# An mLSTM attention and a quantised FFN on one core: products with 128 columns, differences over 32 rows, maxima by transposition

### What does this kernel compute?

```python
log_f = log_sigmoid(fg)
pcs = pad(cumsum(log_f, -1), one zero in front)
log_D = where(tril, pcs[..., 1:, None] - pcs[..., None, 1:], -inf) + ig[..., None, :]
max_log_D = max(log_D, -1)
D = exp(log_D - max_log_D)
C = (q @ k.T) / sqrt(dh) * D
normalizer = maximum(abs(sum(C, -1)), exp(-max_log_D))
hst = (C / (normalizer + eps)) @ v
x = x + layernorm_per_head(hst) * (1 + ln_weight)
x = x + ffn(layernorm(x))          # batch-wide scales
```

### Which lines change?

The inner product's moving operand goes from 65 to 128 columns: it reads on into the neighbouring head's or chunk's values, the results of the four heads lie 128 columns apart in the PSUM bank, and only the first 65 of each are read. The differences run over all 32 rows of a head's group instead of two (the other rows of one operand are zero). The running maximum is turned by a transposition of 98 rows in place of a product with a selection matrix of 4 columns. The first product of the cumulative sum gets 128 columns and the product that spreads the chunk ends gets 96, both padded with zero columns. Three buffers grow by some columns, which GpSimd fills once at the start.

```diff
-        ctx = [at.take(NC, KH, HP * VA) for _ in range(3)]
+        ctx_flat = [at.take(NC * KH * HP * VA + P - VA + 1) for _ in range(3)]
+        ctx = [t[:, 0:NC * KH * HP * VA].rearrange("p (c k v) -> p c k v", c=NC, k=KH) for t in ctx_flat]
...
+        logf_wide = at.take(P)
+        logf = logf_wide[:, 0:NC * NH].rearrange("p (c n) -> p c n", n=NH)
...
+        em_wide = at.take(P)
+        em = em_wide[:, 0:NC * NH].rearrange("p (c n) -> p c n", n=NH)
...
+        MW = (NH - 1) * GZ + 2
...
+        intra_ps = psum[:, O, :].rearrange("p (n x) -> p n x", x=P)[:, :, 0:VA]
...
+                for t in (logf_wide, em_wide):
+                    pool.memset(t, 0.0)
                 for p in range(3):
+                    pool.memset(ctx_flat[p][:, NC * KH * HP * VA:], 0.0)
                     pool.memset(ctx[p][:, :, :, 0:HP * VA:HP * VA - 1], 1.0)
...
-                nc.scalar.activation(num[r % 2][:, 0].rearrange("p k v -> p (k v)"), psum[:, O, 0:NH * VA],
-                                     ACT.Copy).then_inc(s["first_num"], 1)
+                nc.scalar.activation(num[r % 2][:, 0].rearrange("p k (j v) -> p (k j) v", j=HP), intra_ps, ACT.Copy).then_inc(s["first_num"], 1)
...
-                nc.tensor.matmul(to, tri, logf, start=True, stop=False)
+                nc.tensor.matmul(psum[:, G, 2 * P:3 * P], tri, logf_wide, start=True, stop=False)
...
                 for c in range(NC):
-                    nc.tensor.matmul(psum[:, G, c * NH:(c + 1) * NH], m_rows[r % 2][:, c * P:(c + 1) * P],
-                                     hsel, start=True, stop=True)
-                nc.tensor.matmul(psum[:, G, NC * NH:2 * NC * NH], ones, em.rearrange("p c n -> p (c n)"),
+                    nc.tensor.transpose(psum[:, G, c * MW:(c + 1) * MW], m_rows[r % 2][0:MW, c * P:(c + 1) * P],
+                                        ident[0:MW, 0:MW])
+                nc.tensor.matmul(psum[:, G, NC * MW:NC * MW + 96], ones, em_wide[:, 0:96],
                                  start=True, stop=True).then_inc(s["m_nat"], 1)
...
-                        rows = slice((HP * i + j) * GZ, (HP * i + j) * GZ + 2)
+
+                        rows = slice((HP * i + j) * GZ, (HP * i + j + 1) * GZ)
...
                 for n in range(NH):
-                    last = nc.tensor.matmul(psum[:, O, n * VA:(n + 1) * VA], prob[:, n, c * P:(c + 1) * P],
-                                            ctx[r % 3][:, c, n // HP, n % HP * VA:(n % HP + 1) * VA],
-                                            start=True, stop=True)
+
+                    first = ((c * KH + n // HP) * HP + n % HP) * VA
+                    last = nc.tensor.matmul(psum[:, O, n * P:(n + 1) * P], prob[:, n, c * P:(c + 1) * P],
+                                            ctx_flat[r % 3][:, first:first + P], start=True, stop=True)
...
-                own, ends = psum[:, G, 0:NC * NH], psum[:, G, NC * NH:2 * NC * NH]
+                own = psum[:, G, 0:NC * MW].rearrange("p (c x) -> p c x", x=MW)[:, :, 1:MW:GZ]
+                ends = psum[:, G, NC * MW:NC * MW + NC * NH]
...
-                V.tensor_tensor(num[r % 2][:, c].rearrange("p k v -> p (k v)"), psum[:, O, 0:NH * VA],
-                                inter[:, c - 1].rearrange("p k v -> p (k v)"), ALU.add).then_inc(s["num_ready"], 1)
+                V.tensor_tensor(num[r % 2][:, c].rearrange("p k (j v) -> p (k j) v", j=HP), intra_ps,
+                                inter[:, c - 1].rearrange("p k (j v) -> p (k j) v", j=HP), ALU.add).then_inc(s["num_ready"], 1)
```

More of the change, by code:

```diff
@@ L123, in attention_ffn @@
         g_row = at.take(P)
-        nabs, e_f, l_f, logf = (at.take(NC, NH) for _ in range(4))
+        nabs, e_f, l_f = (at.take(NC, NH) for _ in range(3))
+        logf_wide = at.take(P)
+        logf = logf_wide[:, 0:NC * NH].rearrange("p (c n) -> p c n", n=NH)
         f_sb = [at.take(NC, NH) for _ in range(2)]
@@ L128, in attention_ffn @@
         a_rows = [at.take(S) for _ in range(2)]
-        em = at.take(NC, NH)
+        em_wide = at.take(P)
+        em = em_wide[:, 0:NC * NH].rearrange("p (c n) -> p c n", n=NH)
         me = at.take(NC * NH)
@@ L1172, in arguments @@
                                 ends[:, 0:3 * NH].rearrange("p (c n) -> p c n", n=NH), ALU.subtract)
-                V.scalar_tensor_tensor(args[:, N_AT:R_AT], own, -1.0, f_sb[r % 2].rearrange("p c n -> p (c n)"),
+                V.scalar_tensor_tensor(args[:, N_AT:R_AT].rearrange("p (c n) -> p c n", n=NH), own, -1.0, f_sb[r % 2],
                                        ALU.mult, ALU.subtract)
                 cn.wait()
-                V.tensor_tensor(args[:, E_AT:N_AT], me[:, 0:3 * NH], own[:, NH:4 * NH], ALU.subtract)
+                V.tensor_tensor(args[:, E_AT:N_AT].rearrange("p (c n) -> p c n", n=NH),
+                                me[:, 0:3 * NH].rearrange("p (c n) -> p c n", n=NH), own[:, 1:NC, :], ALU.subtract)
                 for j in range(HP):
```

### What does the profiler show before the change?

How to read it: one execution, slowest core, us unless ns; L and a number is a source line. 1 busy time by engine, 2 the same in 40 slices (tenths; PEclk the granted TensorE clock), 3 DMA queues, 4 the chain that set the end, 5 groups by cost and what they waited for, 6 DMA issues and landing times.

```text
span 525.9 us, 8725 instructions
## 1 busy us (share of the span) xinstructions
PE 400.9 (76%) x3051; PEld 296.3 (56%) x3051; DVE 408.0 (78%) x859; ACT 254.1 (48%) x309; POOL 140.7 (27%) x123
## 2 busy tenths in 40 slices
PE   0798969998989998934999997989860000399997
PEld 0677868887778887933444443434320000188886
DVE  3299676789795886654799998999999999865462
ACT  1351425266372643246643444999995443263400
POOL 2331293769775576662000000000001000000000
PEclk9857586769596887575899999999995555599999
DMA  7910102020202001011000000000000000223452
GB/s 224 348 59 2 41 3 81 0 82 2 80 2 82 22 22 42 0 41 41 0 1 0 0 0 1 1 0 0 0 0 1 0 0 0 80 73 104 144 155 86
DMA packets 27440, 23.90 MB, mean 45 GB/s; under 512 B 904, under 2 KB 27144, under 8 KB 27408
## 3 DMA queue, kind: packets, MB, share of 16 engines
q1 hardware_dynamic: 27408, 23.49, 14.3%
HBM read 15.10 MB, written 8.39 MB: 45 GB/s over the span
## 4 chain that ended last, share of the span: by engine, by line
issue 18%; PE 16%; DVE 12%; ACT 7%; POOL 3%; DVEq 1%; ACTq 0%; POOLq 0%
PE psum L1020 12%; DVE arena L1373 4%; PE psum L989 2%; ACT arena L647 2%; DVE arena L1464 2%; ACT arena L696 2%; ACT arena L686 2%; DVE arena L1452 1%; DVE arena L1372 1%; PE psum L977 1%; DVE arena L1458 1%; POOL arena L430 1%; POOL arena L443 0%; DVE arena L1407 0%; ACT arena L596 0%
## 5 line engine op out<-in xcount | busy, mean ns | idle before, releaser
L989 PE MATMUL psum<-arena 128*128 x576 | 125.9, 379 | 8.7 <-ACT arena L647 7.0
L989 PEld LDWEIGHTS psum<-arena 128*128 128x128 f16 x576 | 56.3, 98 | 78.1 <-issue 12.6
L647 ACT ACTIVATE arena<-psum 128x1024 f32 (+1 forms) x48 | 48.8, 1017 | 34.8 <-PE psum L989 34.8
L1020 PE MATMUL psum<-arena 128*128 128x256 f16 x576 | 63.2, 273 | 0.2 <-DVE arena L1541 0.2
L977 PE MATMUL psum<-arena 128*128 128x512 f16 x26 | 9.3, 532 | 67.5 <-DVE arena L1519 65.7
L1020 PEld LDWEIGHTS psum<-arena 128*128 128x128 f16 x576 | 56.2, 98 | 7.4 <-DVE arena L1541 0.5
L484 POOL PARTITION_ALL_REDUCE arena<-arena x4 | 2.4, 610 | 209.9 <-DVE arena L1488 75.4
L918 PE MATMUL psum<-arena 128*128 128x65 f32 x256 | 47.0, 343 | 0.5 <-DVE arena L1225 0.4
L918 PEld LDWEIGHTS psum<-arena 128*128 128x128 f32 x256 | 43.4, 256 | 2.0 <-issue 1.0
L977 PEld LDWEIGHTS psum<-arena 128*128 128x128 f16 x26 | 3.2, 129 | 73.4 <-DVE arena L1519 66.2
L717 ACT ACTIVATE arena<-arena 128x1536 int16 x16 | 24.1, 1565 | 23.4 <-DVE arena L1511 17.6
(11 more groups left out here) (195 smaller groups left out, 819.3 us busy)
## 6 DMA issues: line engine op xcount, KB each, us to landing
arena<-in_x SPq DMA_DIRECT2D x8, 512.0 KB, 8.1
arena<-in_ctx SPq DMA_DIRECT2D x16, 256.0 KB, 3.9
h_rows<-arena SPq DMA_DIRECT2D x8, 512.0 KB, 2.9
arena<-h_rows SPq DMA_DIRECT2D x8, 512.0 KB, 4.5
out_y<-arena SPq DMA_DIRECT2D x7, 512.0 KB, 3.2
arena<-in_L_ffn_w_gate SPq DMA_DIRECT2D x1, 768.0 KB, 8.8
arena<-in_L_ffn_w_up SPq DMA_DIRECT2D x1, 768.0 KB, 10.3
arena<-in_L_ffn_w_down SPq DMA_DIRECT2D x1, 768.0 KB, 9.0
```

The lines of the kernel that those rows point to most:

```text
L647: nc.scalar.activation(gu[:, tb, t * TW:(t + 1) * TW], psum[:, 2 * t:2 * t + 2, :].rearrange("p a b -> p (a b)"), ACT.Copy).then_inc(s[don ...
L989: last = nc.tensor.matmul(psum[:, m, :], wT[:, wp, k, m * P:(m + 1) * P], xs[:, xp, k, ds(tb * S, S)], start=n == 0, stop=n == 3 * KH - 1)
L1020: last = nc.tensor.matmul(ps, os_[:, 2 * p + op, t * S + c * P:t * S + (c + 1) * P], wdT[:, wp, t, :], start=n == 0, stop=n == 3 * FT - 1)
```

### How fast was the old version?

| | before |
|---|---|
| time, median of 3 runs | 527.81 us (527.6 to 528.3) |
| profiled execution, its own time | 527.65 us |
| span of the profiled execution | 525.9 us |
| TensorE busy over the span | 400.9 us (76%) |
| VectorE busy | 408.0 us (78%) |
| ScalarE busy | 254.1 us (48%) |
| GpSimd busy | 140.7 us (27%) |
| mean granted TensorE clock | 0.805 |

### What was predicted before the run?

TensorE, paced by the granted clock, was taken to bound the kernel between 40 and 220 us; 14 us less work, 4 us added back and some saved elsewhere gave about 12 us saved: 516 us, between 496 and 532.

### Faster or slower?

New time over old: 0.9599, so faster.

The kernel takes 506.49 us (median of 4 runs, 506.14 to 508.01) where the kernel before took 527.95 us beside it: a ratio of 0.9599 (95% interval 0.9578 to 0.962), 21.5 us less. The profiled execution took 506.4 us with a span of 504.7 us.

The account below looks back on a forecast made before the run.

Parts of the forecast that it names:

- What bounds the attention: Between 40 and 220 us TensorE, busy 164.91 of 180 us, sets the pace, which follows the granted clock, mean 0.73.
- What widening costs: Inner products: at most 15 ns more for each of 256 records, 4 us in all; 32-row differences cost nothing.
- What it gives: Between 40 and 220 us the mean clock goes from 0.73 to about 0.80, shrinking 165 us of TensorE work by 14 us.
- Fullness as such: On TensorE between 40 and 220 us, fuller products keep the clock up: the likelier outcome, though no row shows it.
- The cap: At full gain VectorE's 142 us between 40 and 220 us would cap the saving near 30 us.
- the forecast's sum: TensorE between 40 and 220 us: 14 us saved, 4 us added back, some for stages outside, about 12 us saved.

### Why was the prediction right, and where its size was off?

The forecast was 516 us in a range from 496 to 532 us, faster with a chance of 0.64. Measured were 506.49 us, 21.5 us less than before instead of 12.

*What bounds the attention.* The forecast said that TensorE sets the pace there and that its pace follows the granted clock. This held, and it is the main cause of the outcome: in the profiled executions the low level of the clock (1.2 GHz) was granted for 71.7 us of the attention instead of 139.9 us, and the mean clock from 40 to 220 us rose from 0.73 to 0.87. The 68.2 us less at half speed are worth up to 34 us of TensorE work; TensorE's busy time fell by 31.3 us. That the clock is a cause and not a companion was shown by running the differences over 32 rows with everything else in the shapes of before: number of records, columns and duration at the high level (1.16 us for sixteen) stayed, the clock rose from 0.73 to 0.77, and the kernel took 520.03 us against 530.59 us (ratio 0.979, interval 0.9711 to 0.987). The same kernel with two rows took 530.77 us against 527.88 us (ratio 1.006), so the new layout in memory gives nothing. Over whole executions the mean clock was 0.820 to 0.834 with 32 rows and 0.790 to 0.817 with two.

*What widening costs.* The forecast put it at most at 4 us, since 128 columns of other products were as quick as 65. Measured at the high level: 1.06 us for eight records of the inner product instead of 1.00, 2 us over 256 records. The differences were free, as said. The Trainium skill ("TensorE: Matmul & The Clock Gate", section "Why this matters for your kernels") says that a single product over 32 rows takes the time of one over 128. The trace of the kernel after agrees: with 128 columns the shortest record takes 270 ns over 32 rows and 274 ns over 128. In sequence they differ, as sixteen records over 32 rows take 1.16 us and eight over 128 rows 1.06 us.

*What it gives.* This is the step whose size was off: the forecast let the mean clock go from 0.73 to about 0.80, and it went to 0.87. The rise itself was called the likelier outcome, though no row showed it, and the 0.80 was worked out from nothing, so it is in part luck that the time came to lie in the range. The forecast laid the low clock on narrow products of three kinds (65 columns, 4 columns, 2 rows) and did not divide the gain among them. The wider inner product alone gave 2.7% (518.92 us against 530.59 us), the 32 rows alone 2.1%, the transposition alone 2.5% (516.9 us), and all parts without the wider inner product 3.1% (514.0 us against 530.59 us); the whole gave 4.0%. So each of the three kinds counts, the wider inner product is not needed for most of the gain, and the parts overlap; the intervals are too wide to rank them.

*Fullness as such.* The forecast guessed that fuller products keep the clock up. This held for the wider inner product (0.80 from 40 to 220 us instead of 0.73) and for the 32 rows (0.77), but not as a general rule. Four products of 122 columns for each sequence, added to the kernel before at the maxima, made it 13 us slower (541.25 us against 527.88 us) at an unchanged clock. The maxima turned by an ordinary product of 98 columns, the rest in the shapes of before, took 527.99 us against 527.88 us, with four times spread from 517.83 to 529.93 us, so no gain is shown there. Which products count for the clock, and at which place in the step, stays open. Nor does the profile's busy share tell it: between 208 and 220 us the kernel before was busy without a gap, at 0.50.

*How the clock changed.* The forecast had the clock kept up, which would be fewer falls. The falls are nearly as many, 12 low stretches ahead of the FFN before and 10 after. What changed is how long they last: leaving out the first and the last, 10 stretches of 9.9 us on the mean became 8 of 4.3 us.

*What was missed.* A f32 transposition has one matmul record where the product with four columns had two, so the maxima fell from 64 records to 32, some 4 us of TensorE work at 0.13 us each. The forecast priced a record of the maxima as before and left the fewer records out of its sum. That the transposition alone gave 14 us is not explained by records alone: the low level fell to 112.6 us as well. The Trainium skill ("TensorE: Matmul & The Clock Gate", section "Part 4: PE-mode transpose") says that the full clock does not engage for transpositions. By that rule the transposition would not have raised the clock; the run shows 0.79 from 40 to 220 us instead of 0.73, and in the kernel after eight transpositions ran in 1.07 us at a clock of 1.00. The measurement decides: the rule does not hold in this kernel.

*The cap.* The forecast saw VectorE as the next limit. In the 40 us from 160 us on, at a clock of 1.00, VectorE is busy 38.13 us, and TensorE's waits for it before the inner products grew from 0.4 to 12.5 us. Ahead of the FFN TensorE was busy 31.6 us less and idle 10.1 us more, which left 21.5 us. With the measured clock the forecast's sum would have given 165 us times (1 - 0.73/0.87), 27 us of TensorE work in place of 14, and so about 25 us saved in place of 12; the longer waits for VectorE are the likely reason that it became 21.5 us. The cap of 30 us itself was not worked out: 180 us less VectorE's 142 us is 38 us.

### What carries over to other kernels?

Where a busy TensorE shows a mean clock well below 1, read the clock's stretches beside the busy share: at the low level records take about twice as long (1.97 us instead of 1.00 for eight of the inner product), and a change that shortens those stretches can pay with hardly less work to do. Try other shapes for products that have to run anyway (more columns alone gained 2.7% here, at about 2 us of cost, and more rows alone 2.1%, at none); not every widening paid (98 columns in an ordinary product: 527.99 us against 527.88 us), and added products cost 13 us. Time the parts one by one and all but one, with the layout alone as a control, since the gains did not add up here (2.1, 2.5 and 2.7% alone, 4.0% together).

### What did the runs show of the hardware?

The number of rows of a product changed the granted clock (0.73 to 0.77 from 40 to 220 us; 0.790 to 0.817 against 0.820 to 0.834 over whole executions) where neither count nor columns nor duration of the records changed, and although the added rows of one operand hold zeros. At the high level the pace of f32 records of 128 rows hardly depends on the columns: eight took 1.00 us with 65 columns, 1.05 us with 4 and 1.06 us with 128.
